# A new order for the attention stages, from revised instruction times

## The diff under test

The change edits tables that only `plan()` reads, and the ranking in `plan()`. The stage times get other values; one hand-over time for all becomes one per releasing engine, with 0.06 us less when the releasing engine is the same one; TensorE parts are charged 0.226 us per `KEEP_UP` matmul ahead of their start; and the rank becomes the earliest start less a lead in microseconds, which each list has for each of the four pairs, where it was the earliest start with the pair's number less `AHEAD` for ties. No instruction, buffer, semaphore or count of `KEEP_UP` matmuls is changed; only their order on the engines can be.

```diff
--- before.py
+++ after.py
@@ -27,58 +27,61 @@
-NORM = [("split", dict(act=0.5, pool=1.25), []), ("mean", dict(pe=0.45, dve=0.6, act=0.5), [("split", "pool")]),
-        ("var", dict(pe=0.3, dve=1.6), [("mean", "act")]), ("root", dict(dve=0.65), [("var", "dve")]),
-        ("diag", dict(dve=0.65, pool=1.1), [("root", "dve")])]
+NORM = [("split", dict(act=0.53, pool=1.25), []), ("mean", dict(pe=0.5, dve=0.6, act=0.53), [("split", "pool")]),
+        ("var", dict(pe=0.9, dve=2), [("mean", "act")]), ("root", dict(dve=0.6), [("var", "dve")]),
+        ("diag", dict(dve=0.01, pool=1), [("root", "dve")])]
 CONV = {
     "norm": (dict(dve=0.1, act=1), []),
     "normhi": (dict(dve=0.35, pool=1.25), [("norm", "act")]),
-    "q": (dict(pe=0.65, act=0.6, dve=0.65), [("normhi", "pool")]),
-    "k": (dict(pe=0.65, act=0.6, dve=0.65), [("normhi", "pool")]),
-    "v": (dict(pe=1.3, dve=0.6, act=0.5, pool=1.25), [("normhi", "pool")]),
-    "S0": (dict(pe=0.65, dve=0.9, act=0.9), [("k", "dve")]),
-    "S1": (dict(pe=0.65, dve=0.9, act=0.9), [("k", "dve")]),
-    "R0": (dict(dve=0.1, pool=1), [("S0", "act")]),
-    "R1": (dict(dve=0.1, pool=1), [("S1", "act")]),
-    "T0": (dict(pe=0.45, act=0.5, dve=0.6), [("R0", "pool")]),
-    "T1": (dict(pe=0.45, act=0.5, dve=0.6), [("R1", "pool")]),
-    "AV": (dict(pe=1.3, act=0.5, dve=0.6), [("T1", "dve"), ("v", "pool")]),
-    "proj": (dict(pe=0.65, dve=0.65), [("AV", "dve")]),
+    "q": (dict(pe=0.79, act=0.6, dve=0.66), [("normhi", "pool")]),
+    "k": (dict(pe=0.79, act=0.6, dve=0.66), [("normhi", "pool")]),
+    "v": (dict(pe=1.35, dve=0.61, act=0.5, pool=1.25), [("normhi", "pool")]),
+    "S0": (dict(pe=0.8, dve=0.9, act=0.9), [("k", "dve")]),
+    "S1": (dict(pe=0.8, dve=0.9, act=0.9), [("k", "dve")]),
+    "R0": (dict(dve=0.09, pool=1), [("S0", "act")]),
+    "R1": (dict(dve=0.09, pool=1), [("S1", "act")]),
+    "T0": (dict(pe=0.46, act=0.47, dve=0.6), [("R0", "pool")]),
+    "T1": (dict(pe=0.46, act=0.47, dve=0.6), [("R1", "pool")]),
+    "AV": (dict(pe=1.5, act=0.47, dve=0.6), [("T1", "dve"), ("v", "pool")]),
+    "proj": (dict(pe=0.75, dve=0.67), [("AV", "dve")]),
 }
 LN1 = {f"{s}1": (d, [(f"{a}1", b) for a, b in needs]) for s, d, needs in NORM}
-LN1["bc1"] = (dict(pe=1.7, dve=0.6, act=0.5, pool=1.25), [("diag1", "pool")])
+LN1["bc1"] = (dict(pe=0.95, dve=0.6, act=0.5, pool=1.25), [("diag1", "pool")])
 PRE = {}
 for _s in ["q0", "k0", "q1", "k1", "v", "q2", "k2", "q3", "k3"]:
-    PRE[_s] = (dict(pe=1.3, dve=0.65) if _s == "v" else dict(pe=0.65, act=0.6, dve=0.65), [("bc1", "pool")])
+    PRE[_s] = (dict(pe=1.35, dve=0.61) if _s == "v" else dict(pe=0.79, act=0.68, dve=0.67), [("bc1", "pool")])
 SCORE, TURN, MIX = {}, {}, {}
 for _u in range(UNITS):
-    SCORE[f"S{_u}"] = (dict(pe=0.25, dve=0.6, act=0.9), [])
-    SCORE[f"R{_u}"] = (dict(dve=0.1, pool=1), [(f"S{_u}", "act")])
-    TURN[f"T{_u}"] = (dict(pe=0.45, act=0.55), [(f"R{_u}", "pool")])
+    SCORE[f"S{_u}"] = (dict(pe=0.46, dve=0.59, act=0.9), [])
+    SCORE[f"R{_u}"] = (dict(dve=0.09, pool=1), [(f"S{_u}", "act")])
+    TURN[f"T{_u}"] = (dict(pe=0.7, act=0.48), [(f"R{_u}", "pool")])
 for _k in range(GROUPS):
-    MIX[f"AV{_k}"] = (dict(pe=1.2, act=0.3, dve=0.35), [(f"T{4 * _k + 3}", "act")])
+    MIX[f"AV{_k}"] = (dict(pe=0.8, act=0.26, dve=0.34), [(f"T{4 * _k + 3}", "act")])
     if _k % 2:
-        MIX[f"Wo{_k // 2}"] = (dict(pe=0.65, dve=0.4), [(f"AV{_k}", "dve")])
+        MIX[f"Wo{_k // 2}"] = (dict(pe=0.75, dve=0.4), [(f"AV{_k}", "dve")])
 POST = {f"{s}2": (d, [(f"{a}2", b) for a, b in needs]) for s, d, needs in NORM[:3]}
-POST["root2"] = (dict(dve=1.2), [("var2", "dve")])
-POST["xrows"] = (dict(pe=0.45, act=1.1), [("mean2", "dve"), ("root2", "dve")])
-POST["gate"] = (dict(pe=1, dve=0.9, act=0.1), [("mean2", "dve"), ("root2", "dve")])
+POST["root2"] = (dict(dve=0.6), [("var2", "dve")])
+POST["xrows"] = (dict(pe=0.46, act=1.05), [("mean2", "dve"), ("root2", "dve")])
+POST["gate"] = (dict(pe=0.9, dve=0.7, act=0.15), [("mean2", "dve"), ("root2", "dve")])
 POST["pick"] = (dict(dve=1.3), [("gate", "dve")])
-POST["rank"] = (dict(pe=1.2, dve=2), [("pick", "dve")])
+POST["rank"] = (dict(pe=0.6, dve=2), [("pick", "dve")])
 for _k in range(2):
-    POST[f"rows{_k}"] = (dict(dve=0.9), [("rank", "dve")])
-    POST[f"cols{_k}"] = (dict(pool=1.8), [("rank", "dve")])
-POST["table"] = (dict(pe=1, dve=0.3), [("rows1", "dve"), ("cols1", "pool")])
-POST["gates"] = (dict(dve=0.6), [("gate", "act")])
+    POST[f"rows{_k}"] = (dict(dve=1.27), [("rank", "dve")])
+    POST[f"cols{_k}"] = (dict(pool=2.35), [("rank", "dve")])
+POST["table"] = (dict(pe=0.9, dve=0.3), [("rows1", "dve"), ("cols1", "pool")])
+POST["gates"] = (dict(dve=0.7), [("gate", "act")])
 LISTS = dict(conv={**CONV, **LN1}, pre=PRE, score=SCORE, turn=TURN, mix=MIX, post=POST)
 LAST_USE = {("norm", "dve"): ("norm", "act"), ("norm", "act"): ("normhi", "pool"), ("normhi", "dve"): ("v", "dve"),
             ("bc1", "dve"): ("bc1", "pool"), ("mean2", "dve"): ("gate", "pe")}
-HOP = 0.13
+
+HOPS = dict(pe=0.24, act=0.19, dve=0.16, pool=0.15, sync=0.1)
+SAME = -0.06
+KEEP_UP_TIME = 0.226
 P_BUFS = 4
 BANKS = dict(score=(0, 1), turn=(2,), mix=(3,), conv=(4, 5), pre=(6,), post=(7,))
@@ -110,7 +113,9 @@
            **{(NP - 1, f"S{_u}"): 1 for _u in range(UNITS)}}
-AHEAD = dict(post=-2, weights=-1, prepare=-1, mix=0, turn=0, score=0, pre=1, conv=2)
+
+LEADS = dict(post=(-0.29, 0.06, -0.04, 3.33), weights=(0, 0, 0, -0.15), prepare=(-0.61, 0, 0, 0), mix=(-0.13, -0.18, 0.14, -0.07),
+             turn=(0.44, 0.1, 0.18, 0.35), score=(-0.08, 0.07, 0.08, 0.14), pre=(0.18, 0.06, 0.27, 0.06), conv=(0.64, 0.22, 0.13, 0.17))
@@ -229,11 +234,13 @@
         for (engine, name), queue in queues.items():
             if queue and all(x in done for x in queue[0][2]):
                 key, length, needs = queue[0]
-                begin = max([free_at.get(engine, 0)] + [done[x] + HOP for x in needs])
-                rank = (begin, key[1] - AHEAD[name])
+                kept = KEEP_UP_TIME * KEEP_UP.get((key[1], key[2]), 0) * (engine == "pe")
+                begin = max([free_at.get(engine, 0) + kept]
+                            + [done[x] + HOPS[x[3]] + SAME * (x[3] == engine) for x in needs])
+                rank = (begin - LEADS[name][key[1]], key[1])
                 if best is None or rank < best[0]:
-                    best = rank, engine, name
-        (begin, _), engine, name = best
+                    best = rank, engine, name, begin
+        _, engine, name, begin = best
         key, length, _ = queues[engine, name].pop(0)
         done[key] = free_at[engine] = begin + length
         order.append((begin, engine, name, key[1], key[2]))
```

## What the kernel has to compute

```python
# block 1: group norm (32 groups), 1x1 convolutions q, k, v, attention with one head over 256 positions
scores = jnp.einsum('bcq,bck->bqk', qf, kf) * c ** (-0.5)
out = jnp.einsum('bqk,bck->bcq', jax.nn.softmax(scores, axis=-1), vf)
x = x + conv1x1(out, wp, bp)
# block 2: layer norm over the 128 channels, attention with 8 heads of 16 over 256 tokens
t = t + L1_attn(ln_t(t))
# block 3: layer norm, top 2 of 8 experts, each silu(x W) * (x V) W2 with 512 hidden columns
t = t + L1_ffn(ln_t(t))
```

## Where the time went without the edit

| | |
|---|---|
| median of 3 runs | 453.23 us (452.76 to 455.05) |
| profiled execution, its own time | 451.36 us |
| span of the profile | 449.6 us |
| TensorE matmul busy | 374.8 us (83%) |
| VectorE busy | 309.1 us (69%) |
| ScalarE busy | 239.0 us (53%) |
| GpSimd busy | 209.9 us (47%) |
| idle-tile matmuls (L1239), whole kernel | 85.2 us, 254 of them |

### One profiled run, no edit

One profiled execution on the slowest core, in us unless ns is written; L12 is line 12 of the kernel. 1 busy time (PEld: TensorE's weight loads), 2 busy tenths in 40 slices (PEclk: granted clock), 3 DMA queues, 4 the chain that ended last, 5 costly groups with the idle time before them and its releaser, 6 DMA issues.

```text
span 449.6 us, 7475 instructions
## 1 busy us (share of the span) xinstructions
PE 374.8 (83%) x2277; PEld 266.7 (59%) x2277; DVE 309.1 (69%) x848; ACT 239.0 (53%) x631; POOL 209.9 (47%) x233
## 2 busy tenths in 40 slices
PE   6758778999999979987987777779989999889924
PEld 2343556667777645664555343348878787778812
DVE  3773668778776986668486744587777777677816
ACT  1143377898896866786686533215344443434404
POOL 5121324755662565247532611454656666566320
PEclk8899999999999998999899598889999999999985
DMA  5100000000000000050025007001111111110026
GB/s 135 17 1 1 0 1 1 1 1 2 1 0 1 25 1 0 1 165 1 1 71 164 1 1 233 0 23 28 41 39 32 40 38 39 34 38 19 17 84 199
DMA packets 19447, 16.90 MB, mean 38 GB/s; under 512 B 4778, under 2 KB 16306, under 8 KB 19408
## 3 DMA queue, kind: packets, MB, share of 16 engines
q1 hardware_dynamic: 16912, 12.21, 9.1%
q0 software_dynamic: 2496, 4.21, 3.3%
HBM read 12.66 MB, written 4.65 MB: 39 GB/s over the span
## 4 chain that ended last, share of the span: by engine, by line
PE 49%; DVE 22%; ACT 10%; issue 9%; DMA 4%; POOL 2%; SPq 1%; another core or an unknown queue 0%; DVEq 0%; ACTq 0%; POOLq 0%
PE bank L1232 8%; PE bank L1234 7%; PE bank L1233 6%; PE bank L1239 6%; PE bank L1455 4%; PE bank L1323 4%; PE bank L1357 4%; ACT p L765 3%; PE bank L1366 3%; PE bank L1446 2%; DVE p L1186 2%; PE bank L1335 2%; PE bank L1457 2%; DMA pt<-ys_dram 1%; DMA p<-in_L_ffn_W 1%
## 5 line engine op out<-in xcount | busy, mean ns | idle before, releaser
L657 POOL TENSOR_TENSOR p<-p,rinv 128x512 f32<-128x512 f32 x64 | 66.4, 1039 | 80.0 <-DVE rinv L1053 80.0
L1239 PE MATMUL bank<-idle_x 128*128 128x512 bf16 x254 | 85.2, 435 | 15.7 <-ACT p L765 6.6
L765 ACT ACTIVATE p<-bank,nmax 128x256 f32<-128x256 f32 x128 | 60.0, 481 | 8.6 <-DVE nmax L1047 5.7
L674 POOL DMA_INDIRECT ys_dram<-diag,out_row x39 | 39.4, 1010 | 44.0 <-DVE diag L1208 25.9
L1239 PEld LDWEIGHTS bank<-idle_x 128*128 128x128 bf16 x254 | 24.9, 109 | 52.2 <-issue 17.5
L826 ACT ACTIVATE p<-bank 128x512 f32<-128x512 f32 x39 | 23.3, 598 | 54.3 <-PE bank L1234 54.3
L775 ACT COPY pt<-bank 128x512 f32<-128x512 f32 x64 | 37.8, 591 | 25.5 <-PE bank L1323 25.4
L667 POOL DMA_INDIRECT ln<-xs_dram,in_row x39 | 40.9, 1049 | 16.5 <-issue 11.3
L1047 DVE TENSOR_REDUCE nmax<-bank 128x2 f32<-128x512 f32 x64 | 42.9, 671 | 1.4 <-PE bank L1357 1.4
L1186 DVE SCALAR_TENSOR_TENSOR p<-p,bank 128x512 f32<-128x512 f32 x39 | 26.8, 688 | 22.8 <-ACT p L826 17.9
L1323 PE MATMUL bank<-ident,p 128*128 128x128 f32 x256 | 39.9, 280 | 1.8 <-POOL p L657 1.8
(11 more groups left out here) (270 smaller groups left out, 942.2 us busy)
## 6 DMA issues: line engine op xcount, KB each, us to landing
pt<-ys_dram SPq DMA_DIRECT2D x4, 512.0 KB, 5.4
stream<-in_x SPq DMA_DIRECT2D x4, 256.0 KB, 3.5
xs_dram<-w_raw SPq DMA_DIRECT2D x4, 256.0 KB, 2.2
p<-in_L_ffn_W SPq DMA_DIRECT2D x4, 256.0 KB, 5.3
pt<-in_L_ffn_W SPq DMA_DIRECT2D x4, 256.0 KB, 3.8
out<-stream SPq DMA_DIRECT2D x4, 256.0 KB, 2.2
xc<-in_L_ffn_W SPq DMA_DIRECT2D x3, 256.0 KB, 2.8
sq<-in_L_ffn_V SPq DMA_DIRECT2D x3, 256.0 KB, 3.1
```

The source lines that it names most:

```text
L657: g.tensor_tensor(out=p1[:, u % P_BUFS], in0=p1[:, u % P_BUFS], op=ALU.mult, in1=rinv1[:, u, :].unsqueeze(2).to_broadcast([128, KT, HW])). ...
L674: g.indirect_dma_start(ys_dram, bass.IndirectOffsetOnAxis(ap=out_row[:, n:n + 1], axis=0), y_tok[:, n % XBUFS], None, bounds_check=ROWS - ...
L765: a.activation(p1[:, u % P_BUFS, q], sc[:, q], ACT.Exp, bias=nmax1[:, u, q:q + 1], accum_out=sum1[:, u, q:q + 1]).then_inc(l1_exp, 1)
L1239: m.matmul(o[:], idle_x[:, 0:128], idle_x[:], start=True, stop=True)
```

## A guess before measuring

The prediction took TensorE to set the pace in the reordered stages, with its idle time and lost clock recoverable: 453.2 - 4.5 (idle time) - 0.5 (clock) = 448.2 us, with a range of 442.5 to 455 us.

## On the chip

The edit saved 2.4% of the run time.

The kernel after takes 440.57 us (median of 10 runs), the kernel before 453.18 us beside it (median of 10): a ratio of 0.976, with a 95% interval of 0.9709 to 0.9812. The times are medians of all ten runs, while the ratio and its interval leave out slow runs, which is why the ratio is 0.976 and not 0.972.

A forecast was written before the change was run, and what follows sets the result against it.

The forecast's parts named there:

- TensorE sets the pace: In the reordered stages TensorE is busiest, 48.89 of 50 us from 100 to 150 us; an order can return its 25.2 us idle.
- a quarter of 18.3 us of idle time in three windows: In the windows at 45, 150 and 200 us, about a quarter of TensorE's idle time returns, 4.5 us.
- Nothing from the weight load of 5.67 us in the last window: Last window, where ScalarE's order has this load ahead of softmax work: no gain counted, as its table time stays 4 us.
- The clock term: In the last window, where the clock falls to 0.83, 0.5 us was counted as coming back from the clock.
- better times in the table order the hand-overs better: Better table times should order hand-overs so TensorE waits less in the windows at 45, 150 and 200 us; 4.5 us.
- the expert tiles and the end stay as they are: The expert tiles and the kernel's end were taken as unchanged, with no term in the sum.
- The way to the other side: Leads put unready parts first; TensorE waits some 4 us more in the last stretches, about 457 us; slower by over 0.5%: 0.16.

## Review

### Why the prediction was wrong in size and in its reason

**The main cause.** The kernel became faster because the new order, from pair 2's first scores on, interleaves score units, row tables and weight copies so that TensorE hardly waits and keeps its clock. From those scores to the last scores it takes 78.7 us instead of 96.9 us: TensorE's idle time fell from 14.4 to 4.2 us and the granted clock rose from 0.91 to 1.00. The last scores start 20.9 us earlier, and 12.2 us of that reach the expert tiles. With the new order only from pair 2's scores on, and the old order ahead of them, the kernel took 444.81 us against 455.25 us for the kernel before (ratio 0.9738, where the whole change has 0.976). The opposite splice, with the new order only ahead of that point, took 461.37 us, 1.3% more; its trace puts most of that on the seam between the two orders, so what the early part alone is worth stays open.

**That TensorE sets the pace, and its idle time, with the clock lost by it, is what an order can give back:** right. No engine's busy time changed by more than 1.6 us, and the span fell by 13.3 us.

**The estimate that a quarter of 18.3 us of idle time in three windows comes back, 4.5 us:** the term was mis-sized. In the window from 45 to 100 us only 1.4 us came back, in those from 150 to 200 us and from 200 to 230 us 4.3 and 2.8 us, together 8.5 us of the 18.3, although the windows of the kernel after hold other work by then. A quarter was a guess that no row bore.

**Nothing from the weight load of 5.67 us in the last window, because its assumed time in the table stays 4 us, and 0.5 us from the clock:** this step failed. The assumed time stayed, but the order is a result of all the times and leads together, and the copy that waited is elsewhere in it. In the kernel before ScalarE stood 2.31 us before that copy, TensorE 2.96 us behind it, and for some 8 us then, from 249 to 257 us, the granted clock was 0.50. With nothing but the assumed load time raised from 4 to 8 us in the kernel before, it took 450.86 us against 457.57 us. So the place of these copies, with the neighbours that move along, could give 6.7 us, where the sum had 0.5 us for the window. In the kernel after none of the copies waits for its load ahead of the last scores, and the clock is 1.00 up to there. The clock term was mis-sized as well: from pair 2's first scores to the last scores TensorE's busy time fell from 82.5 us for 536 matmuls to 74.5 us for 521. Less some 2 us for the 15 matmuls, that is about 6 us of clock, an estimate from these rows.

The Trainium skill, page "Trainium Architecture — The Big Picture", section "Inside one NeuronCore", says that each engine runs its own instruction stream and meets the others only at semaphores. This trace agrees: an exponential was held up for 2.31 us behind a copy on the same engine, by a load that it had no need of.

**That better times in the table order the hand-overs better:** this reason fell. With the new times and the old rank the kernel took 488.06 us against 457.57 us, 30 us slower. With the new leads and the old times it took 476.89 us, 19 us slower. With both, it is 12.6 us faster. What the change brings is the one order that its times and leads pick out together. Moving a single lead from -0.13 to -0.11 us in the kernel after made it 476.57 us against 457.57 us for the kernel before. The new times are of use as a judge of a finished order: each engine's order followed with them puts the last row table at 275 us in the kernel before, 257 us in the kernel after, and 287 us both with the old rank and with that one lead moved (292, 279, 326 and 313 us in the traces).

**That the expert tiles and the end stay as they are:** right for these, and incomplete. From the first expert gather to the end of the span it is 153.6 us before and 152.5 us after. But the sum had nothing for the stretch ahead of that gather. In the kernel before the last pair's row table comes at 292.3 us and the first gather at 296.0 us, so the stages that `plan()` orders do not end at about 262 us, nor do the expert tiles start at about 275 us, as the text ahead of the prediction has it. From the last scores to the first gather it is 38.9 us before and 47.6 us after: the last scores start 20.9 us earlier, the gather 12.2 us. Of the 8.7 us, 3.2 are found: from the last output projection to the last pair's mean the kernel after needs 5.9 us where the one before needs 2.7 us, because pair 2's row table and nine idle-tile matmuls, at 2.88 us for the nine instead of 2.12 us, stand in between. About as much, 3.3 us, is lost between the last scores and that projection (15.4 against 12.0 us), where pair 2's leftover `post` parts and weight copies share the engines; what exactly holds it there was not tested. The other 2 us lie between the mean and the gather and were not looked into.

**The way to the other side, that leads put parts in the wrong place:** it did not come to pass here, but in the kernels with one half of the change or with one lead moved it did, in another form and larger than the 4 us forecast. With that one lead moved by 0.02 us the last scores started 8.2 us earlier than in the kernel after, but the four pairs' row tables came at 238, 260, 286 and 313 us instead of 193, 221, 254 and 279 us. The last table is what releases the expert tiles, and each table takes 21 to 27 us from the one ahead of it when nothing else is left to run beside it.

### What to carry to other kernels

An order made by a greedy scheduler is one sample of many: a truer time table or a plausible priority does not by itself make a better one, so judge the resulting order, first by the sum that a true table gives for all of it and then on the chip, and not by the quality of its inputs. Read such a change by two numbers, when the last item of the dense list starts and when each link of the slow serial list is done; finishing the dense list early is worth nothing if the serial one is then run alone. In a strict per-engine order look first for an item that waits for a load ahead of work that others need, and count the clock that the matmul engine loses behind the wait with the wait itself.

### What was not expected of the hardware

In the kernel before a TensorE wait of 2.96 us was followed by some 8 us at a granted clock of 0.50, in which 16 small matmuls took 1.93 us instead of 1.00 us. On the chain the groups of matmuls from 249.3 to 256.4 us take 6.3 us, and groups of the same kinds take 3.4 us at the full clock from 227.6 to 232.6 us. So the clock cost about 2.9 us, as much again as the wait; that is an estimate from these rows. Idle-tile matmuls show the two levels well: at the full 2.4 GHz nine of them take 2.12 us, 0.24 us each, and at 1.2 GHz fourteen take 5.91 us, 0.42 us each (the chain of the kernel after, at 264 us, where the granted clock is 0.50 up to 269 us). At the full clock a single one is shown with 0.38 us or more, because consecutive matmuls overlap: nine times 0.38 us would be 3.4 us.

```profile
255.27 2.12 PE bank L1246 x9
...
264.24 5.91 PE bank L1246 x14
```

The Trainium skill, page "TensorE: Matmul & The Clock Gate", section "Wait — 56ns, not 53.3ns?", gives 426.7 ns from start to start for matmuls of 512 columns at the lower clock and about 216 ns at the full one. The fourteen agree with the first figure: the last of them start at 268.05, 268.48, 268.90 and 269.33 us. The nine lie a little above the second, since their time includes the end of the last one.
